# Moving the eight weight loads of a four-stage transformer kernel from SP's DMA queue to one issued by ScalarE

## The chip, the cores and the metric

One Trainium2 chip, all 8 NeuronCores, each with its own two of the 16 sequences; no core talks to another. Every core copies the same weights from device memory. The metric is the device time in microseconds of the slowest core. TensorE is called PE here, VectorE DVE, ScalarE ACT, GpSimd POOL and SyncE SP, as in the profile.

## The reference, cut to what matters

Four layers with a residual and a layer norm behind each, on x of 16 x 256 x 256 in float32:

```python
x = layernorm(x + selective_scan(x, A_log, D, x_proj_w, dt_proj_w, dt_proj_b))
x = layernorm(x + ternary_ffn(x, W_up, W_gate, W_down))     # 256 -> 1024 -> 256
x = layernorm(x + windowed_attention(x, w_qkv, w_out))      # 16 heads, window 64
x = layernorm(x + silu_ffn(x, w_gate, w_up, w_down))        # 256 -> 1024 -> 256
```

The scan is `h = exp(delta*A) * h + (delta*u) * B`, `y = sum over n of h * C`, over 256 steps with 16 states n. The ternary layer needs `scale = mean(|W|)` over a whole weight before it can round that weight to -scale, 0 or scale; so each of its three weights is read twice by the engines, first for the sum of sizes and then for the rounding.

## The kernel before

A core keeps its two sequences (j = 0 and 1) in SBUF throughout. The work of both is cut into pieces named `j.stage.kind.numbers`, with the stages P (projections), S (scan), A (ternary layer), B (attention) and C (last layer). One written-out list per engine (`ORDER_TEXT`, lines 45 to 138) gives the order in which that engine does its pieces; semaphores tie the lists together. Within a list nothing is reordered.

What the steps of the scan do, by piece:

- `P.bcproj` (ACT, L711) copies the projected rows of B and C to `bc_rows`, which lies in `o_ch`; `P.rows` (SP, L623) stores them to device memory; `S.C.n` and `S.B.n` (SP, L642) read two rows back, spread over all 128 partitions, into `cs`/`gate` (four slots for C) and `bs` (two slots for B). The reading loads wait for the store.
- `P.xproj`, `P.abs`, `P.exp`, `P.ln` (ACT, L708, L724, L729, L732) and `P.relu` make delta.
- `S.dA.i` (ACT, two activations at L741) makes exp(delta*A) for state i in one of three PSUM banks, so it waits for the scan of state i-3.
- `S.dbu.n` makes the scan's input for two states in one of four slots: on DVE with B spread by PE, or on POOL with B loaded (`0.S.dbu.2`, `0.S.dbu.5` and four of sequence 1, L485). The pieces `dbu` go strictly one after the other, whichever engine does them.
- `S.state.i` (DVE, L872) scans; `S.prod.n` (POOL nearly always, L494) multiplies by C; `S.sum.n` (PE, L1065) adds up.

The eight large loads are pieces of SP's list. `S.raw.n` (L614) brings the three weights of the ternary layer, 1024 KB each, to `w_raw`. `S.sizes.n` (ACT, L503) sums their sizes, `S.scales.n` (PE and DVE) makes the scale, `S.ternary.n` (ACT, L777 and L780) rounds. `S.weight.0` to `S.weight.4` (the helper `load`, L596) bring the weights of attention (`qkv_raw` 768 KB, `w_out` 256 KB) and of the last layer (`w_gate`, `w_up`, `w_down`, 1024 KB each). ACT reads `qkv_raw` in `S.qkv` (L784); PE waits for the other four ahead of `0.B.k`. SP's list begins

```
0.P.rows 0.S.raw.0 0.S.C.0 0.S.B.2 0.S.C.1 1.P.rows 0.S.C.2 0.S.raw.1 0.S.B.5 0.S.C.3 ...
```

Ahead of it SP issues x of both sequences (`x_ch`, L599), the projection weights (`w_xp`, `w_dt`) and the parameters (`par`), all L596. In ACT's list, before, stand

```
0.P.bcproj 0.P.xproj 0.P.abs 0.P.b_turn 0.P.exp 0.P.ln 1.P.bcproj 0.P.decay 1.P.xproj 0.S.dA.0
0.S.dA.1 0.S.sizes.0 0.S.dA.2 0.S.dA.3 0.S.dA.4 1.P.abs 1.P.relu ...
```

All pieces' waits are written with the piece (`Signal.wait`, L171); a wait that is an instruction of its own shows as ACTq, DVEq, POOLq, PEq or SPq. PE begins with eight matmuls that only warm it up (L1012). From stage A's second half on no load is in flight but four stores at the end.

Of the kernel before, what the change touches and what calls it, by code (L numbers as in the profile page):

```python
# [11 lines left out]
P = 128  # L12
D = 256
DH = D // P
# [6 lines left out]
EK = E // P  # L21
# [50 lines left out]
        1.C.down.1.0.2 1.C.down.1.0.3 1.C.down.1.1.0@1 1.C.down.1.1.1 1.C.down.1.1.2 1.C.down.1.1.3  # L72
    """,
    "act": """
        0.P.bcproj 0.P.xproj 0.P.abs 0.P.b_turn 0.P.exp 0.P.ln 1.P.bcproj 0.P.decay 1.P.xproj 0.S.dA.0
        0.S.dA.1 0.S.sizes.0 0.S.dA.2 0.S.dA.3 0.S.dA.4 1.P.abs 1.P.relu 0.S.dA.5 0.S.dA.6 0.S.dA.7 0.S.dA.8
        0.S.dA.9 1.P.exp 0.S.sizes.1 1.P.ln 0.S.dA.10 0.S.dA.11 1.P.b_turn 0.S.dA.12 0.S.ternary.0 0.S.dA.13
        0.S.dA.14 0.S.dA.15 0.S.sizes.2 1.S.dA.0 1.S.dA.1 0.S.ternary.1 1.S.dA.2 1.S.dA.3 1.S.dA.4
        0.S.ternary.2 1.S.dA.5 1.S.dA.6 1.S.dA.7 0.A.turn.0 0.A.ffn.0.0 0.S.qkv 0.A.ffn.0.1 0.A.ffn.0.2
        0.A.high.0 0.A.ffn.0.3 1.S.dA.8 0.A.ffn.0.4 1.S.dA.9 0.A.high.1 0.A.ffn.0.5 1.S.dA.10 1.S.dA.11  # L80
        0.A.ffn.0.6 1.S.dA.12 0.A.high.2 0.A.ffn.0.7 1.S.dA.13 1.S.dA.14 0.A.high.3 1.S.dA.15 0.B.turn.1
        1.S.high2.0 1.A.turn.0 0.B.k 0.B.q 1.A.ffn.0.0 1.A.ffn.0.1 1.S.high2.1 1.A.ffn.0.2 1.A.ffn.0.3
        1.A.high.0 1.A.ffn.0.4 1.A.ffn.0.5 0.B.score.0.0 1.A.ffn.0.6 1.A.ffn.0.7 1.A.high.2 0.B.score.0.1
# [46 lines left out]
        1.C.norm.3.0 1.C.norm.3.1  # L130
    """,
    "sp": """
        0.P.rows 0.S.raw.0 0.S.C.0 0.S.B.2 0.S.C.1 1.P.rows 0.S.C.2 0.S.raw.1 0.S.B.5 0.S.C.3 0.S.C.4
        0.S.raw.2 0.S.C.5 0.S.C.6 1.S.B.1 0.S.C.7 1.S.C.0 1.S.C.1 1.S.B.3 1.S.B.5 1.S.C.2 0.S.weight.0
        1.S.C.3 1.S.C.4 0.S.weight.1 1.S.B.7 0.S.weight.2 1.S.C.5 1.S.C.6 0.S.weight.3 1.S.C.7 0.S.weight.4
        0.C.store.0 0.C.store.1 1.C.store.0 1.C.store.1
    """,
}
# [35 lines left out]
def build(nc, xT, params, xprojT, dtT, wupT, wgateT, wdownT, wqkvT, woutT, wgT2, wuT2, wdT2, out):  # L174
# [3 lines left out]
    with ExitStack() as ctx:  # L178
        def sb(name, shape, dt=F32):
            return ctx.enter_context(nc.sbuf_tensor(name, shape, dt))  # L180
# [6 lines left out]
        w_out = sb("w_out", [P, DH, D])  # L187
# [5 lines left out]
        w2_raw = [sb(f"w_{name}2", shape) for name, shape in (("gate", [P, DH, E]), ("up", [P, DH, E]),  # L193
                                                              ("down", [P, EK, D]))]
# [90 lines left out]
        w_raw = nc.alloc_sbuf_tensor_at("w_raw", [P, 3, 2 * E], F32, offset=at_hidden)  # L285
        qkv_raw = nc.alloc_sbuf_tensor_at("qkv_raw", [P, DH, 3 * D], F32, offset=at_turned)
# [6 lines left out]
        def sem(name):  # L293
            return ctx.enter_context(nc.semaphore(name))
# [4 lines left out]
        s_load = [sem(f"loaded_{n}") for n in range(5)]  # L299
# [12 lines left out]
        s_raw = [sem(f"loaded_raw_{n}") for n in range(3)]  # L312
# [103 lines left out]
        def await_bank(number, *piece):  # L416

            held = holders(number)
            at = held.index(piece)
            if at:  # L420
                j, _, *before = held[at - 1]
                signal, count = freed(*before)
                signal.wait(nc.tensor, j, count)
            elif number in BANKS_DA:
                scn.wait(nc.tensor, SEQS - 1, NS)
            elif number == BANK_B:
                dbu.wait(nc.tensor, SEQS - 1, NP)
# [6 lines left out]
        def pieces(which, eng, piece, prepare=None):  # L434

            for j, stage, kind, *at in ORDERS[which]:
                if prepare and j == 0:
                    prepare((stage, kind, *at))
                if not shared(which, eng, j, stage, kind, *at):
                    piece(j, kind, *at)  # L440
# [152 lines left out]
        @block.sync  # L593
        def _(sp_):
            def load(dst, src, lot):
                sp_.dma_start(dst, src).then_inc(s_load[lot], 16)  # L596

            def rows_of(j):
                sp_.dma_start(x_ch[j][:], xT[:, j * T:(j + 1) * T].rearrange("(k p) t -> p k t", p=P)  # L599
                              ).then_inc(x_in[j], 16)  # L600

            rows_of(0)
            load(w_xp[:], xprojT.rearrange("(k p) e -> p k e", p=P), 0)
            load(w_dt[:], dtT, 1)
            load(par[:], params, 2)
            rows_of(1)
            weights = ((qkv_raw, wqkvT), (w_out, woutT), (w2_raw[0], wgT2), (w2_raw[1], wuT2), (w2_raw[2], wdT2))

            def piece(j, kind, *at):
                if kind == "raw":  # L610

                    n = at[0]
                    w, rows = ((wupT, DH), (wgateT, DH), (wdownT, EK))[n]
                    sp_.dma_start(w_raw[:, n, :].rearrange("p (k e) -> p k e", k=rows),  # L614
                                  w.rearrange("(k p) e -> p k e", p=P)).then_inc(s_raw[n], 16)
                elif kind == "weight":
                    n = at[0]
                    dst, w = weights[n]
                    load(dst[:], w.rearrange("(k p) e -> p k e", p=P), 4 if n == 0 else 3)
                elif kind == "rows":  # L620

                    bch.wait(sp_, j, 1)
                    sp_.dma_start(scratch[j], bc_rows[j]).then_inc(s_rows[j], 16)  # L623
                elif kind in ("B", "C"):

                    n = at[0]
                    sp_.wait_ge(s_rows[j], 16)
                    if kind == "C":
                        k = j * NP + n
                        slot, loaded, row = cs[k % SLOTS_C], c_in[k % SLOTS_C], NS  # L630
                        if k >= SLOTS_C:
                            ch.wait(sp_, (k - SLOTS_C) // NP, (k - SLOTS_C) % NP + 1)
                    else:
                        k = B_LOADED.index((j, n))
                        slot, loaded, row = bs[k % SLOTS_B], b_in[k % SLOTS_B], 0
                        if k >= SLOTS_B:
                            before, unit = B_LOADED[k - SLOTS_B]
                            dbu.wait(sp_, before, unit + 1)
                        if k == 1:
                            drm.wait(sp_, SEQS - 1, 1)  # L640
                            bcm.wait(sp_, SEQS - 1, 1)
                    sp_.dma_start(slot[:], scratch[j, row + 2 * n:row + 2 * n + 2].partition_broadcast(P)  # L642
                                  ).then_inc(loaded, 16)
                elif kind == "store":
                    t = at[0]
                    xn[3 + t].wait(sp_, j, 1)
                    sp_.dma_start(out[j * T + t * P:j * T + (t + 1) * P, :], x_tok[j][:, t]).then_inc(odma.sem, 16)

            pieces("sp", sp_, piece)
            odma.wait(sp_, SEQS - 1, 16 * TT)  # L650

# [41 lines left out]
        def _(act):  # L693
            act.preload_act_table_set("natural_log_exp_and_others")
            def prepare(part):
# [5 lines left out]
                elif part == ("B", "score", 0, 0):  # L701
                    act.wait_ge(s_const, CONST_ALL)

            def piece(j, kind, *at):
                if kind == "xproj":
                    drm.wait(act, j, 1)
                    dtp.wait(act, j - 1, 1)
                    act.activation(dr[:], bank(j, "P", kind)[:, 0:T], ACT.Copy).then_inc(drc.sem, 1)  # L708
# [39 lines left out]
                elif kind == "turn":  # L748

                    k = at[0]  # L750
# [5 lines left out]
                elif kind == "ffn":  # L756
                    f, e = at
                    ug[f].wait(act, j, e + 1)
                    if f == 0:
                        hd[f].wait(act, *((j, e - 1) if e >= 2 else (j - 1, EK - 1 + e)))  # L760
                        dst, scale = th[:, e % 2], half_s[:]
                    else:
# [3 lines left out]
                        dst, scale = th2[:, e // 2 % 2, e % 2], 0.5  # L766
# [4 lines left out]
                elif kind == "ternary":  # L771

                    n = at[0]
# [26 lines left out]
                elif kind == "score":  # L800
# [9 lines left out]
                    for n, h in enumerate(heads):  # L810
                        dst = P0[:, u % 2, h] if b == 0 else P1[:, u % 2, h, T - WIN:T]
# [4 lines left out]
                elif kind == "ptrans" and at[1] != 1:  # L816
# [4 lines left out]
                    dst = PT0[:, u % 2, 0:2] if b == 0 else PT1[:, u % 2]  # L821
                    act.activation(dst.rearrange("p a b -> p (a b)"), bank(j, "B", kind, u, b)[:], ACT.Copy
                                   ).then_inc(pta.sem, 1)
                elif kind == "rd":
# [3 lines left out]
                    act.activation(rd_ch[:], bank(j, "B", kind, g)[:, 0:T], ACT.Copy).then_inc(rdc.sem, 1)  # L828

            pieces("act", act, piece, prepare)  # L830

        @block.vector
# [426 lines left out]
```

## Time and profile before

| | us |
|---|---|
| median of 3 runs | 188.19 (187.07 to 189.49) |
| the profiled execution, its own time | 188.04 |
| its span on the slowest core, core 4 | 186.3 |
| spans of the eight cores | 183.8 to 186.3 |
| PE, DVE, ACT, POOL busy (core 4) | 149.2, 144.3, 124.8, 96.9 |

The span runs from the first to the last instruction of a core; the 1.7 us between 186.3 and 188.04 lie outside it. All traffic of the kernel is on one DMA queue, q1: 8656 packets and 14.54 MB. The digits in the strips of the profile are tenths of a slice of 4.66 us.

### The profile page before, as it was taken

The page shows a single profiled execution, that of the slowest core. Times are in us where ns is not written, and L with a number is a line of the kernel's source. Part 1 is how long each engine was busy: PE and PEld are TensorE (multiplying, and loading weights), DVE is VectorE, ACT ScalarE, POOL GpSimd, SP SyncE. Part 2 cuts the span into 40 slices and gives each one's busy share as a digit, 9 for nine tenths or more (in the row PEclk, how much of TensorE's full clock was granted, in tenths as well). Part 3 has the DMA queues.
Part 4 walks back from the last instruction along what each step waited for, and adds up shares of the span by engine and source line. Part 5 has one row for each costly group of instructions (what it writes and reads, how often), then busy time and mean ns, then how long its engine had stood idle before and what let it go on. Part 6 is the DMA issues. An engine that isn't in the chain of part 4 may idle for free.

```text
span 186.3 us, 3314 instructions; the slowest of 8 cores (183.8 to 186.3 us)
## 1 busy us (share of the span) xinstructions
PE 149.2 (80%) x1122; PEld 128.7 (69%) x1122; DVE 144.3 (77%) x278; ACT 124.8 (67%) x323; POOL 96.9 (52%) x71
## 2 busy tenths in 40 slices
PE   7855384274749942895999999999999999999990
PEld 2524283263649832884998796867879899999990
DVE  0188999879989999976489979596986767496853
ACT  2287989999986872405697988989897525445100
POOL 7303999985999994883786501127910033002021
PEclk9999879859969995798799999999999999999999
DMA  4599989571685996000000000000000000000011
GB/s 113 88 219 231 256 216 220 153 121 48 147 305 145 235 287 237 0 0 4 0 2 0 5 0 0 4 0 0 0 5 0 4 2 0 4 0 0 4 56 56
DMA packets 8672, 14.74 MB, mean 79 GB/s; under 512 B 784, under 2 KB 4560, under 8 KB 8656
## 3 DMA queue, kind: packets, MB, share of 16 engines
q1 hardware_dynamic: 8656, 14.54, 30.6%
q8 instruction: 9, 0.15, 0.3%
q14 instruction: 7, 0.06, 0.1%
HBM read 13.94 MB, written 0.59 MB: 78 GB/s over the span
## 4 chain that ended last, share of the span: by engine, by line
PE 56%; ACT 14%; DVE 13%; issue 7%; DMA 5%; POOL 3%; POOLq 0%; SPq 0%; DVEq 0%; ACTq 0%
PE ps L1035 27%; PE ps L1137 8%; ACT ps L741 6%; PE ps L1184 5%; DMA bs<-bc_rows 4%; PE ps L1209 3%; DVE hs L872 2%; PE ps L1065 2%; ACT w_raw L777 2%; PE ps L1171 2%; PE ps L1173 2%; PE ps L1172 2%; PE ps L1012 2%; PE ps L1104 2%; DVE x_tok L901 2%
## 5 line engine op out<-in xcount | busy, mean ns | idle before, releaser
L872 DVE TENSOR_TENSOR_SCAN hs<-ps,hs 128x512 f32<-128x512 f32 x24 | 28.4, 1210 | 1.8 <-ACT ps L741 1.7
L741 ACT ACTIVATE ps<-delta,A_neg 128x255 f32<-128x255 f32 x64 | 26.7, 462 | 4.5 <-DVE hs L872 4.3
L812 ACT ACTIVATE P<-ps,nb 128x128 f32<-128x128 f32 (+1 forms) x64 | 24.5, 412 | 2.0 <-DVE nb L975 1.4
L1065 PE MATMUL ps<-ident,hs 128*128 128x128 f32 x96 | 16.4, 330 | 9.0 <-POOL hs L494 9.0
L494 POOL TENSOR_TENSOR hs<-hs,cs 128x1024 f32<-128x1024 f32 x8 | 19.2, 2405 | 4.9 <-DVE hs L872 3.2
L1065 PEld LDWEIGHTS ps<-ident,hs 128*128 128x128 f32 x96 | 14.2, 174 | 9.7 <-POOL hs L494 9.7
L687 POOL TENSOR_TENSOR rstd<-var_eps,half_neg 128x2 f32<-128x2 f32 (+1 forms) x10 | 6.3, 635 | 24.1 <-DVE var_eps L895 23.8
L537 POOL TENSOR_TENSOR Kx<-k_parts,head 128x1024 fp32r<-128x1024 f32 x6 | 11.4, 1893 | 13.6 <-DVE k_parts L947 8.8
L1137 PE MATMUL ps<-w_down,h_lo 128*128 128x256 f32 x48 | 14.2, 315 | 4.6 <-DVE hid L930 4.1
L485 POOL TENSOR_TENSOR hs<-du,bs 128x1024 f32<-128x1024 f32 x4 | 9.5, 2368 | 12.5 <-DMA bs<-bc_rows 10.5
L923 DVE SCALAR_TENSOR_TENSOR th<-th,ps 128x256 f32<-128x256 f32 x32 | 13.1, 415 | 3.4 <-ACT gate L770 2.5
L768 ACT ACTIVATE th<-ps 128x256 f32<-128x256 f32 x16 | 6.2, 385 | 14.3 <-PE ps L1035 14.2
L975 DVE TENSOR_REDUCE nb<-ps 128x2 f32<-128x384 f32 (+1 forms) x24 | 13.8, 595 | 2.0 <-PE ps L1173 1.8
L812 ACT ACTIVATION_READ_ACCUMULATOR P<-ps,nb 128x1 f32 x64 | 14.3, 224 | 0.0
L1184 PE MATMUL ps<-ident,P 128*128 128x128 f32 x96 | 13.3, 275 | 0.2 <-DVE PT L982 0.2
L1137 PE MATMUL ps<-w_down,h_hi 128*128 128x256 f32 x48 | 13.4, 298 | 0.0
L1137 PEld LDWEIGHTS ps<-w_down,h_lo 128*128 128x128 f32 x48 | 9.9, 206 | 5.0 <-issue 4.2
L755 ACT ACTIVATE x_hi<-ps 128x512 fp32r<-128x512 f32 x6 | 3.6, 598 | 13.6 <-PE ps L1104 13.5
L1089 PE MATMUL ps<-ident,b_tok 128*128 128x128 f32 x40 | 7.2, 310 | 5.8 <-DVE hs L485 5.8
L1184 PEld LDWEIGHTS ps<-ident,P 128*128 128x128 f32 x96 | 11.0, 140 | 1.3 <-issue 0.6
L1035 PE MATMUL ps<-x_lo,w_up 128*128 128x256 f32 x32 | 9.3, 314 | 2.2 <-DVE hid L930 2.1
L485 DVE TENSOR_TENSOR hs<-du,ps 128x1024 f32<-128x1024 f32 x8 | 9.7, 1208 | 1.6 <-PE ps L1089 1.6
(177 smaller groups left out, 532.3 us busy)
## 6 DMA issues: line engine op xcount, KB each, us to landing
cs<-bc_rows SPq DMA_DIRECT2D x8, 256.0 KB, 7.0
gate<-bc_rows SPq DMA_DIRECT2D x8, 256.0 KB, 9.0
bs<-bc_rows SPq DMA_DIRECT2D x6, 256.0 KB, 6.8
w_raw<-wupT SPq DMA_DIRECT2D x1, 1024.0 KB, 8.3
w_raw<-wgateT SPq DMA_DIRECT2D x1, 1024.0 KB, 12.6
w_raw<-wdownT SPq DMA_DIRECT2D x1, 1024.0 KB, 11.2
w_gate<-wgT SPq DMA_DIRECT2D x1, 1024.0 KB, 9.4
w_up<-wuT SPq DMA_DIRECT2D x1, 1024.0 KB, 13.0
```

Source lines behind the costliest of these rows:

```text
L485: eng.tensor_tensor(hs_slots[g % STATES], du[j][:].unsqueeze(1).broadcast_to([P, 2, DH, T]), rows.unsqueeze(2).broadcast_to([P, 2, DH, T]) ...
L494: eng.tensor_tensor(hs_slots[g % STATES], hs_slots[g % STATES], cs[g % SLOTS_C][:].unsqueeze(2).broadcast_to([P, 2, DH, T]), ALU.mult).the ...
L537: eng.tensor_tensor(Kx[:, u % 2], k_parts[:, u].bitcast(F32).unsqueeze(1).broadcast_to([P, HU, T]), head[:].unsqueeze(2).broadcast_to([P, ...
L741: last = act.activation(dA[g % len(dA)][:, h, 1:], delta[j][:, h, 1:], ACT.Exp, scale=A_neg[:, h, i:i + 1])
L812: last = act.activation(dst, bank(j, "B", kind, u, b)[:, n * wid:(n + 1) * wid], ACT.Exp, bias=nb[:, u % 2, q, h:h + 1], accum_out=den[:, ...
L872: dve.tensor_tensor_scan(flat, dA[(j * NS + i) % len(dA)].rearrange("p h t -> p (h t)"), flat, 0.0, ALU.mult, ALU.add).then_inc(scn.sem, 1)
L923: dve.scalar_tensor_tensor(m, m, 1.0, pb[:, 0:T], ALU.add, ALU.mult).then_inc(mmd[f].sem, 1)
L975: dve.tensor_reduce(nb[:, u % 2, q, h0:h0 + n], bank(j, "B", kind, u, b)[:, :n * wid].rearrange("p (n w) -> p n w", n=n), AX.X, ALU.max, n ...
L1035: last = nc.tensor.matmul(dst, l, r, start=n == 0, stop=n == len(pairs) - 1)
L1065: last = nc.tensor.matmul(y[:, t * D + h * P:t * D + (h + 1) * P], hs_slots[(j * NP + n) % STATES][:, m, h, t * P:(t + 1) * P], ident[:], ...
L1137: last = nc.tensor.matmul(pb[:, 0:D], l, r, start=q == 0 and n == 0, stop=q == EK // 2 - 1 and n == len(terms) - 1)
L1184: last = nc.tensor.transpose(pb[:, n * P:(n + 1) * P], x, ident[:])
```

## The change

The eight pieces `S.raw.0` to `S.raw.2` and `S.weight.0` to `S.weight.4` leave SP's list and stand in ACT's, and ACT issues them with its own `dma_start`, so on a DMA queue of its own. Sources, targets, sizes and semaphores are the same; none of the eight has a wait of its own, before or after. The order of all other pieces is the same on every engine.

```diff
     "act": """
-        0.P.bcproj 0.P.xproj 0.P.abs 0.P.b_turn 0.P.exp 0.P.ln 1.P.bcproj 0.P.decay 1.P.xproj 0.S.dA.0
-        0.S.dA.1 0.S.sizes.0 0.S.dA.2 0.S.dA.3 0.S.dA.4 1.P.abs 1.P.relu 0.S.dA.5 0.S.dA.6 0.S.dA.7 0.S.dA.8
-        0.S.dA.9 1.P.exp 0.S.sizes.1 1.P.ln 0.S.dA.10 0.S.dA.11 1.P.b_turn 0.S.dA.12 0.S.ternary.0 0.S.dA.13
-        0.S.dA.14 0.S.dA.15 0.S.sizes.2 1.S.dA.0 1.S.dA.1 0.S.ternary.1 1.S.dA.2 1.S.dA.3 1.S.dA.4
-        0.S.ternary.2 1.S.dA.5 1.S.dA.6 1.S.dA.7 0.A.turn.0 0.A.ffn.0.0 0.S.qkv 0.A.ffn.0.1 0.A.ffn.0.2
-        0.A.high.0 0.A.ffn.0.3 1.S.dA.8 0.A.ffn.0.4 1.S.dA.9 0.A.high.1 0.A.ffn.0.5 1.S.dA.10 1.S.dA.11
+        0.P.bcproj 0.S.raw.0 0.P.xproj 0.P.abs 0.P.b_turn 0.P.exp 0.P.ln 1.P.bcproj 0.P.decay 1.P.xproj
+        0.S.dA.0 0.S.dA.1 0.S.sizes.0 0.S.dA.2 0.S.raw.1 0.S.dA.3 0.S.dA.4 1.P.abs 1.P.relu 0.S.dA.5
+        0.S.dA.6 0.S.dA.7 0.S.dA.8 0.S.dA.9 1.P.exp 0.S.sizes.1 1.P.ln 0.S.raw.2 0.S.dA.10 0.S.dA.11
+        1.P.b_turn 0.S.dA.12 0.S.ternary.0 0.S.dA.13 0.S.dA.14 0.S.dA.15 0.S.sizes.2 0.S.weight.0 1.S.dA.0
+        1.S.dA.1 0.S.ternary.1 1.S.dA.2 0.S.weight.1 1.S.dA.3 1.S.dA.4 0.S.ternary.2 1.S.dA.5 0.S.weight.2
+        1.S.dA.6 1.S.dA.7 0.A.turn.0 0.A.ffn.0.0 0.S.qkv 0.S.weight.3 0.A.ffn.0.1 0.A.ffn.0.2 0.A.high.0
+        0.A.ffn.0.3 0.S.weight.4 1.S.dA.8 0.A.ffn.0.4 1.S.dA.9 0.A.high.1 0.A.ffn.0.5 1.S.dA.10 1.S.dA.11
...
     "sp": """
-        0.P.rows 0.S.raw.0 0.S.C.0 0.S.B.2 0.S.C.1 1.P.rows 0.S.C.2 0.S.raw.1 0.S.B.5 0.S.C.3 0.S.C.4
-        0.S.raw.2 0.S.C.5 0.S.C.6 1.S.B.1 0.S.C.7 1.S.C.0 1.S.C.1 1.S.B.3 1.S.B.5 1.S.C.2 0.S.weight.0
-        1.S.C.3 1.S.C.4 0.S.weight.1 1.S.B.7 0.S.weight.2 1.S.C.5 1.S.C.6 0.S.weight.3 1.S.C.7 0.S.weight.4
+        0.P.rows 0.S.C.0 0.S.B.2 0.S.C.1 1.P.rows 0.S.C.2 0.S.B.5 0.S.C.3 0.S.C.4 0.S.C.5 0.S.C.6 1.S.B.1
+        0.S.C.7 1.S.C.0 1.S.C.1 1.S.B.3 1.S.B.5 1.S.C.2 1.S.C.3 1.S.C.4 1.S.B.7 1.S.C.5 1.S.C.6 1.S.C.7
         0.C.store.0 0.C.store.1 1.C.store.0 1.C.store.1
...
+                if kind == "raw":
+                    n = at[0]
+                    w, rows = ((wupT, DH), (wgateT, DH), (wdownT, EK))[n]
+                    act.dma_start(w_raw[:, n, :].rearrange("p (k e) -> p k e", k=rows),
+                                  w.rearrange("(k p) e -> p k e", p=P)).then_inc(s_raw[n], 16)
+                elif kind == "weight":
+                    n = at[0]
+                    dst, w = weights[n]
+                    act.dma_start(dst[:], w.rearrange("(k p) e -> p k e", p=P)).then_inc(s_load[4 if n == 0 else 3], 16)
```

## Rows read from the trace of the kernel before

**Rows 1.** The page, part 2, 40 slices of 4.66 us, core 4.

```profile
DVE  0188999879989999976489979596986767496853
ACT  2287989999986872405697988989897525445100
PEclk9999879859969995798799999999999999999999
DMA  4599989571685996000000000000000000000011
```

**Rows 2.** The chain of waits from 5 to 25 us: start, length, what.

```profile
6.42 1.70 DMA bc_rows<-o_ch
...
8.52 8.27 DMA bs<-bc_rows
...
16.96 2.34 POOL hs L485
19.30 2.32 POOL hs L494
...
21.67 1.53 PE ps L1065 x8
```

**Rows 3.** Timeline of ACT: start, length, instruction, idle time before it and its releaser.

```profile
6.02 0.37 ACT L711 ACTIVATE o_ch<-ps 32x256 f32<-32x256 f32 x1 [3.94 <-PE ps L1035]
7.08 0.39 ACT L708 ACTIVATE dr<-ps 128x256 f32<-128x256 f32 x1 [0.69 <-PE ps L1035]
...
15.13 1.91 ACT L503 ACTIVATE w_up<-w_raw 128x2048 fp32r<-128x2048 f32 x1 [1.54 <-DMA w_raw<-wupT]
...
17.04 2.45 ACT L741 ACTIVATE ps<-delta,A_neg 128x255 f32<-128x255 f32 x6
...
26.18 1.90 ACT L503 ACTIVATE w_gate<-w_raw 128x2048 fp32r<-128x2048 f32 x1
...
37.47 1.90 ACT L503 ACTIVATE w_down<-w_raw 128x2048 fp32r<-128x2048 f32 x1
```

**Rows 4.** Timeline of DVE, same columns.

```profile
6.85 0.17 DVE L838 TENSOR_SCALAR d_one<-par 128x2 f32<-128x2 f32 x1 [5.58 <-DMA par<-params]
...
18.00 2.34 DVE L872 TENSOR_TENSOR_SCAN hs<-ps,hs 128x512 f32<-128x512 f32 x2 [0.87 <-ACT ps L741]
20.25 1.20 DVE L485 TENSOR_TENSOR th<-du,ps 128x1024 f32<-128x1024 f32 x1
```

**Rows 5.** Timeline of SP's queue: start and length of each DMA issue.

```profile
0.81 0.44 SPq L599 DMA_DIRECT2D x_ch<-xT  x1
...
6.81 0.42 SPq L614 DMA_DIRECT2D w_raw<-wupT  x1
8.14 0.34 SPq L642 DMA_DIRECT2D cs<-bc_rows  x1
...
12.24 0.66 SPq L614 DMA_DIRECT2D w_raw<-wgateT  x1
```

**Rows 6.** Stretches: PE, PEld, DVE, ACT, POOL busy, granted clock, DMA share, GB/s.

```profile
1.00:2.00 1.00, 0.74 (x2) 0.28 (x3) 0.26 (x4) 1.00 (x1) 0.76 (x8) 1.00 0.02 6
2.00:3.00 1.00, 1.00 (x4) 0.35 (x3) 0.00 (x0) 0.08 (x1) 0.86 (x4) 1.00 0.76 260
...
8.00:13.00 5.00, 3.56 (x18) 1.92 (x16) 2.86 (x5) 4.09 (x12) 0.00 (x0) 1.00 0.89 166
...
17.00:26.00 9.00, 4.98 (x30) 4.39 (x29) 8.13 (x9) 8.48 (x23) 8.66 (x4) 0.81 0.94 223
26.00:34.00 8.00, 3.59 (x28) 2.88 (x27) 7.97 (x11) 7.97 (x13) 7.92 (x6) 1.00 0.96 231
...
84.00:178.00 94.00, 91.31 (x766) 81.39 (x767) 71.95 (x166) 64.75 (x213) 31.42 (x20) 0.98 0.01 2
```

**Rows 7.** The page, part 6: size and median us from issue to landing.

```profile
w_raw<-wupT SPq DMA_DIRECT2D x1, 1024.0 KB, 8.3
w_raw<-wgateT SPq DMA_DIRECT2D x1, 1024.0 KB, 12.6
w_raw<-wdownT SPq DMA_DIRECT2D x1, 1024.0 KB, 11.2
```

**Rows 8.** Instructions of line 722, ACT's wait for the parameters: times seen, first and last start.

```profile
L722 ACTq EVENT_SEMAPHORE  x2: 17/17/17, 7.1 to 17.2; - x2
```

More of the change, by code:

```diff
@@ L606, in _ @@
             rows_of(1)
-            weights = ((qkv_raw, wqkvT), (w_out, woutT), (w2_raw[0], wgT2), (w2_raw[1], wuT2), (w2_raw[2], wdT2))
             def piece(j, kind, *at):
[L610 to L620, printed above, removed]
+                if kind == "rows":
                     bch.wait(sp_, j, 1)
@@ L702, in prepare @@
                     act.wait_ge(s_const, CONST_ALL)
+            weights = ((qkv_raw, wqkvT), (w_out, woutT), (w2_raw[0], wgT2), (w2_raw[1], wuT2), (w2_raw[2], wdT2))
             def piece(j, kind, *at):
-                if kind == "xproj":
+                if kind == "raw":
[7 more added lines that the diff above has]
+                    act.dma_start(dst[:], w.rearrange("(k p) e -> p k e", p=P)).then_inc(s_load[4 if n == 0 else 3], 16)
+                elif kind == "xproj":
                     drm.wait(act, j, 1)
```

## The prediction

> **What bounds the kernel now.** I read the strips of the page first. The DMA engines are nearly full in slices 2 to 8 and empty from slice 16 on, DVE and ACT are full from slice 3 on, and later it is PE [rows 1]. From 84 to 178 us PE is busy 91.31 of 94 us at a granted clock of 0.98 [rows 6]: nothing there waits for a load, so whatever the front part gains or loses reaches the end undiminished, and only the first 55 us or so can give anything.
>
> Then the chain of waits. It says that the store of the B and C rows (1.70 us) and the load of `bs` behind it (8.27 us) lead to POOL's dbu at 16.96 and on through prod and sum to 23.2 us [rows 2]. Read alone, that promises several microseconds for a `bs` that doesn't stand behind 1024 KB of weights. So the third view is the engine that receives it. DVE's next step that needs POOL's dbu is its own dbu at 20.25, and POOL's ended at 16.96 + 2.34 = 19.30 [rows 2, 4]: there is 0.95 us of slack. What DVE really stood for is 0.87 us ahead of the scan at 18.00, released by ACT [rows 4]. And ACT was late because it stood 1.54 us ahead of `sizes.0` for the first raw load, which landed at 6.81 + 8.3 = 15.1 [rows 3, 5, 7]. The true bound of this stage is the landing of raw.0, by way of ACT and DVE; `bs` is a second path, 0.95 us behind.
>
> **The change part by part.** *When ACT issues.* ACT deals with its waits in order. The parameters had landed when DVE used them at 6.85, yet ACT's wait for them shows at 7.1, only when the activation before it, which waited for PE, had gone at 7.08 [rows 3, 4, 8]. I take it that a DMA in ACT's list stands in that order too. Then raw.0 goes at about 6.05, when bcproj has what it waits for (6.02 [rows 3]), in place of 6.81: -0.75 us. Once waits are met ACT deals with instructions ahead of its data path: its second wait of line 722 shows at 17.2, while the six activations listed ahead of it run from 17.04 to 19.5 [rows 3, 8]. So raw.1 goes when the wait of `sizes.0` is met, at about 15.2 (before: 12.24), and raw.2 with `sizes.1` and ln, at about 26.3.
>
> *Who shares with raw.0.* Until now C.0, B.2 and C.1 stood behind it. They are issued from 8.14 on [rows 5]; from issue to the first bytes the first load of all took about 1.2 us (0.81; the stretch from 1 to 2 us moves 6 GB/s, the next 260 [rows 6]), so they begin at about 9.5, while the whole stretch from 8 to 13 us moves 166 GB/s [rows 6]. By 9.5 raw.0 has some 0.2 MB, and 0.8 MB are still to come, against 0.77 MB of rows. How two queues share isn't in this trace, where all is on one. The bounds: the rows take nothing (0 us) or as much as raw.0 gets, 0.77 MB at 223 GB/s [rows 6], 3.5 us. If an engine takes a piece of each in turn, a piece is 2 KB of rows (256 KB over 128 partitions) against 4 KB of weight (one row of `wupT`), so the rows take half of what raw.0 gets: 0.4 MB at a rate near 250 GB/s, +1.6 us. I take that. Sum: raw.0 lands 1.6 - 0.75 = 0.85 us later, at about 15.9, with bounds of -0.75 and +2.75.
>
> In the Trainium skill, the page DMA: Bandwidth & Descriptors (Queues, rings and completion order) says that each DMA engine takes turns between the queues it has work for, a packet at a time; no run here shows it yet. Its section Issuing engines are not separate DMA queues speaks against the change: loads issued by several engines run on the same 16 DMA engines, so a second queue saves only issue time. By that rule the bytes of this stage would take as long as before, and the rows above, with the engines near full, agree that no bandwidth is free here.
>
> *What the delay costs.* ACT and DVE both wait there now, so a later raw.0 costs one for one: +0.85 us. An earlier one gains at most 0.87, the whole of DVE's idle time [rows 4].
>
> *bs.* It lands about 0.8 to 2.5 us sooner, since the same bytes began 0.75 sooner and raw.1 is out of the way. Worth 0: DVE's dbu at 20.25 isn't waiting for it, and moves only with DVE's scans. Without it the second path would still be 0.95 us behind; with raw.0 later it is further behind.
>
> *raw.1 and raw.2.* raw.1 has from 15.2 to 26.18, 11 us; raw.2 from 26.3 to 37.47, again 11 us [rows 3]. They took 12.6 and 11.2 us, but in a queue behind up to 1.3 MB of other loads [rows 7]. From 15.2 on, raw.1 and the four row loads in flight or due are 2 MB; at 223 GB/s that is 9 us, so it lands by 24.5 at the latest, 1.7 us ahead. For raw.2, 1 MB and three row loads at 231 GB/s are 7.6 us [rows 6], landing at about 35.5, 2 us ahead. Cost 0; if that cover is gone, ACT waits, and DVE behind it. The five `weight` loads go a few microseconds earlier or later than before, and are used long after landing: 0.
>
> *The issue itself.* It holds SP's queue for 0.34 to 0.66 us, 0.44 mostly [rows 5]. On ACT eight of them are 3.5 us, at worst all on the path. Seven stand behind activations of 0.8 to 2 us that are already on their way, and raw.0 in the 0.69 us for which ACT waits for PE anyway [rows 3]: 0. SP loses eight issues, and with them nothing that anyone waits for.
>
> *Sum.* 188.04 (the profiled execution) + 0.85 = 188.9. That execution lies 0.15 under the median of the three runs, so I forecast 189.0 for the median. The change is within what can't be told from none: a measurement of this kernel tells about 2%, or 3.8 us.
>
> **The rivals.** *First: ACT issues raw.0 at the very start, and it delays x.* If a DMA does not stay behind a waiting activation, raw.0 goes at about 0.9 us, together with `x_ch` and `w_xp`. It then shares with them in the 2 to 4 us where DMA already moves 260 GB/s [rows 6], and is 1 MB against 0.4 MB. A megabyte at 166 to 223 GB/s is 4.7 to 6.3 us; if the most of it goes in between, PE's first real matmul, ready behind the warm-up only 0.5 us or so after its data, comes 2 to 5.5 us later, say 3.9. Back come the 0.87 us of DVE, since raw.0 is then early: 188.2 + 3.9 - 0.9 = 191.2. It decides as soon as raw.0 is issued ahead of the landing of `w_xp`. Against it speaks the in-order wait of line 722 [rows 8], which is a wait, though, and not a DMA. The Trainium skill speaks for it: the page Advanced Engine Details and Errata (Sequencer Loop) has engine instructions wait for their semaphores in a queue while control instructions are started at once.
>
> *Second: faster.* Arbitration favours the queue that came first, or the 0.75 us earlier start counts more than the sharing: raw.0 at 14.4 or sooner, `bs` sooner as well, DVE's 0.87 us gone: 187.3. If the chain of waits is right against my reading and `bs` is worth its time, more: up to the 4 us by which it could land sooner, 184.2. For it speaks the chain; against it, DVE's slack [rows 2, 4].
>
> *Third: raw.1 or raw.2 lands late.* With 12.6 and 11.2 us as before, from 15.2 and 26.3 [rows 7], they land at 27.8 and 37.5, ACT waits 1.6 us ahead of `sizes.1`: 188.2 + 0.85 + 1.6 = 190.6.
>
> *Fourth: the issues aren't hidden on ACT.* Those from raw.1 to weight.2, five at 0.44, fall where ACT is full: 189.0 + 2.2 = 191.2.
>
> *Fifth: nothing at all changes,* as ACT issues when SP did: 188.2. It is inside the forecast's own range.
>
> **How the numbers follow.** The forecast (with the fifth) 0.46, own range 187.9 to 190.2; first rival 0.27; second 0.14, of which 0.04 for more than 2%; third 0.08; fourth 0.05. Range: 187.2 (second rival) to 192.0 (the first with somewhat more than its middle). Slower by over 2%, above 191.95: the upper quarter to half of the first rival, and third and fourth together, 0.12. Faster by over 2%, under 184.4: 0.04. Within 2%: 0.84.
>
> **What would show it.** Right: an issue of `w_raw<-wupT` on ACT's queue at about 6.1, ACT's `sizes.0` (L503) starting at 15.5 to 16.5 behind that DMA, DVE's idle time ahead of its third scan grown to 1.5 us or so, POOL's dbu before 16.5, no wait of ACT for a DMA at `sizes.1` and `sizes.2`, and the stretch of PE at the end unchanged. Wrong: an issue at about 1 us and bcproj later than 6.02 by microseconds (first rival); `sizes.0` before 15 and no idle time of DVE (second); ACT waiting for `w_raw` near 26 or 37 (third); gaps of 0.4 us between activations behind an issue (fourth).

## The result, and the profile after

The changed kernel takes 194.95 us (median of 4 runs, 193.06 to 195.82) against 188.8 us for the kernel before, run beside it (4 runs, 187.07 to 189.49). The ratio is 1.031, 95% interval 1.019 to 1.043: slower, and outside the range that was forecast (187.2 to 192.0); by its interval the loss can be a little under 2%. Ratios in this document leave out the executions in which the cores of a die, or one of them, ran visibly longer at a lower clock (the one at 195.82 here); medians and ranges have them in. The profiled execution took 193.06 us. Its slowest core, 7, has a span of 191.3 us against 186.3 before. All line numbers of the changed kernel from L708 on are one higher than before.

The list of the cores' spans already says that this is not one smooth delay:

```profile
core 0: 185.1 us, clock 0.942
core 1: 191.1 us, clock 0.911
core 2: 191.1 us, clock 0.916
core 3: 188.4 us, clock 0.900
core 4: 184.7 us, clock 0.917
core 5: 191.3 us, clock 0.910
core 6: 185.9 us, clock 0.927
core 7: 191.3 us, clock 0.911
```

Four cores are near 191, three stand where the cores of before stood (183.8 to 186.3), one is between. The further views in this section are of core 7. The timeline of ACT answers to [rows 3] and [rows 8]: start, length, instruction, idle time before it and who ended it.

```profile
6.85 0.37 ACT L712 ACTIVATE o_ch<-ps 32x256 f32<-32x256 f32 x1 [4.76 <-PE ps L1036]
6.85 0.43 ACTq L700 DMA_DIRECT2D w_raw<-wupT  x1
...
13.32 0.37 ACTq L700 DMA_DIRECT2D w_raw<-wgateT  x1
13.32 1.26 ACT L742 ACTIVATE ps<-delta,A_neg 128x255 f32<-128x255 f32 x3
14.52 1.90 ACT L503 ACTIVATE w_up<-w_raw 128x2048 fp32r<-128x2048 f32 x1
...
28.60 0.87 ACT L742 ACTIVATE ps<-delta,A_neg 128x255 f32<-128x255 f32 x2 [6.40 <-DVE hs L873]
```

The issue of raw.0 starts with bcproj, at 6.85, and not at 0.9. `sizes.0` (L503) starts at 14.52 without any wait. What grew is further on: 6.40 us of idle time, ended by DVE. The chain of waits of the same core answers to [rows 2]:

```profile
7.24 5.86 DMA bc_rows<-o_ch
...
13.12 0.33 SPq L631
...
13.50 10.11 DMA bs<-bc_rows
...
23.78 2.34 POOL hs L485
26.12 2.31 POOL hs L494
...
28.48 1.97 PE ps L1066 x8
30.44 0.32 PE ps L1076 x2
30.76 1.05 PE ps L1090 x4
```

It has the same members as before, with other sizes. The 32 KB store of the rows, issued 0.39 us behind raw.0, takes 5.86 us in place of 1.70. `bs` behind it takes 10.11 us in place of 8.27, and is issued at 13.50 where it went at 8.52. POOL's dbu starts at 23.78 in place of 16.96. The 6.82 us between are 4.16 of the store, 1.84 of `bs`, and 0.82 of bcproj, which starts at 6.85 in place of 6.02. The last of these is hardly the change's: this core issues no large load before it, and in the runs below that have raw.0 behind the store (e1, e4, e9, e10) bcproj starts anywhere from 5.5 to 6.7 us. DVE's timeline, beside [rows 4]:

```profile
16.89 3.44 DVE L873 TENSOR_TENSOR_SCAN hs<-ps,hs 128x512 f32<-128x512 f32 x3
26.21 1.22 DVE L485 TENSOR_TENSOR th<-du,ps 128x1024 f32<-128x1024 f32 x1 [5.87 <-issue]
...
31.95 1.22 DVE L485 TENSOR_TENSOR hs<-du,ps 128x1024 f32<-128x1024 f32 x1 [1.16 <-PE ps L1090]
```

"issue" names no releaser, but POOL's 23.78 + 2.34 = 26.12 is 0.09 us ahead of that start: DVE waited for POOL's dbu. Before, it used that dbu at 20.25 with no wait, 0.95 us after it was there. So POOL's 6.82 us of delay, less 0.95 of slack, are the 5.87 us of idle time, give or take the 0.09 us of such hand-offs.

The page's part 6, beside [rows 7], has the big loads themselves taking less time from issue to landing:

```profile
w_raw<-wupT ACTq DMA_DIRECT2D x1, 1024.0 KB, 6.4
w_raw<-wgateT ACTq DMA_DIRECT2D x1, 1024.0 KB, 10.1
w_raw<-wdownT ACTq DMA_DIRECT2D x1, 1024.0 KB, 6.7
```

raw.0 took 6.4 us (8.3 before) and landed at 6.85 + 6.4 = 13.25, raw.1 landed at 13.32 + 10.1 = 23.4. Both landed sooner than before (15.1 and 24.8); raw.2 did not: issued at 32.29 instead of 22.05, as all of ACT's work was late by then, it landed at 39.0 and not at 33.3. What stayed behind on SP's queue came later, and that was what someone waited for. The shorter times are not the work of the second queue: with raw.0 ahead of the store on one queue (e2) it took 5.4 to 6.5 us.

### The profile page after: what moved, and what is told of

It reads as the page before. It is cut to its first block, busy times and chain, and to the rows that moved or that the text cites. A ratio compares the mean times of both kernels' runs of the same rounds, so it can differ in the third digit from the quotient of the medians.

```text
span 191.3 us, 3314 instructions; the slowest of 8 cores (184.7 to 191.3 us)
## 1 busy us (share of the span) xinstructions
PE 150.8 (79%) x1122; PEld 130.0 (68%) x1122; DVE 144.6 (76%) x278; ACT 125.2 (65%) x323; POOL 97.1 (51%) x71
## 4 chain that ended last, share of the span: by engine, by line
PE 56%; DVE 16%; DMA 8%; issue 8%; ACT 6%; POOL 4%; POOLq 0%; DVEq 0%; SPq 0%; ACTq 0%
PE ps L1036 24%; PE ps L1138 10%; DMA bs<-bc_rows 5%; PE ps L1185 5%; DMA bc_rows<-o_ch 3%; PE ps L1210 3%; DVE hs L873 3%; PE ps L1066 3%; DVE hs L485 2%; POOL hs L485 2%; PE ps L1172 2%; PE ps L1174 2%; PE ps L1173 2%; PE ps L1013 2%; ACT ps L742 2%
## 5 line engine op out<-in xcount | busy, mean ns | idle before, releaser
L1066 PE MATMUL ps<-ident,hs 128*128 128x128 f32 x96 | 17.1, 339 | 12.9 <-POOL hs L494 12.9
L1066 PEld LDWEIGHTS ps<-ident,hs 128*128 128x128 f32 x96 | 14.9, 180 | 13.6 <-POOL hs L494 13.6
L1138 PE MATMUL ps<-w_down,h_lo 128*128 128x256 f32 x48 | 14.7, 323 | 3.8 <-DVE hid L931 3.8
L537 POOL TENSOR_TENSOR Kx<-k_parts,head 128x1024 fp32r<-128x1024 f32 x6 | 11.4, 1898 | 12.3 <-DVE k_parts L948 7.6
L924 DVE SCALAR_TENSOR_TENSOR th<-th,ps 128x256 f32<-128x256 f32 x32 | 13.2, 414 | 3.1 <-ACT gate L771 2.5
L769 ACT ACTIVATE th<-ps 128x256 f32<-128x256 f32 x16 | 6.2, 385 | 14.3 <-PE ps L1036 14.2
L1185 PE MATMUL ps<-ident,P 128*128 128x128 f32 x96 | 13.2, 275 | 0.2 <-DVE PT L983 0.2
L1138 PEld LDWEIGHTS ps<-w_down,h_lo 128*128 128x128 f32 x48 | 10.3, 214 | 4.4 <-issue 4.1
L1090 PE MATMUL ps<-ident,b_tok 128*128 128x128 f32 x40 | 8.1, 338 | 6.1 <-DVE hs L485 6.1
## 6 DMA issues: line engine op xcount, KB each, us to landing
w_raw<-wgateT ACTq DMA_DIRECT2D x1, 1024.0 KB, 10.1
```

Source lines behind the costliest of these rows:

```text
L537: eng.tensor_tensor(Kx[:, u % 2], k_parts[:, u].bitcast(F32).unsqueeze(1).broadcast_to([P, HU, T]), head[:].unsqueeze(2).broadcast_to([P, ...
L924: dve.scalar_tensor_tensor(m, m, 1.0, pb[:, 0:T], ALU.add, ALU.mult).then_inc(mmd[f].sem, 1)
L1066: last = nc.tensor.matmul(y[:, t * D + h * P:t * D + (h + 1) * P], hs_slots[(j * NP + n) % STATES][:, m, h, t * P:(t + 1) * P], ident[:], ...
L1138: last = nc.tensor.matmul(pb[:, 0:D], l, r, start=q == 0 and n == 0, stop=q == EK // 2 - 1 and n == len(terms) - 1)
L1185: last = nc.tensor.transpose(pb[:, n * P:(n + 1) * P], x, ident[:])
```

## The experiments

Two theories stood against each other at first. *The order:* the store of the rows, and `bs` after it, wait because a 1024 KB load was issued just ahead of them, on whichever queue. *The queue:* two queues with work at once slow each other, or ACT's issues hurt. Ratios below are against the kernel before on the same chip, with 95% intervals.

**raw.0 behind the store again (e1).** ACT's list only; raw.0 is issued with what xproj waits for, 0.67 us after the store.

```diff
-        0.P.bcproj 0.S.raw.0 0.P.xproj 0.P.abs
+        0.P.bcproj 0.P.xproj 0.S.raw.0 0.P.abs
```

> raw.0 stands one piece later in ACT's list, behind xproj (7.1 us in the trace of before), so it is issued after the store of the B and C rows (6.4 us); all eight weight loads stay on ACT's queue. Theory 1 (order of arrival: a DMA engine works off what an earlier DMA brought to it before it turns to a later one, whichever queue each is on): the store lands within 2.5 us of its issue, C.0 and B.2 as before or sooner (B.2 landed by 17.5 us), no idle time of DVE over 1 us ahead of its dbu near 20 us, all cores within 183 to 187 us, time 0.985 to 1.005 of before. Rival (two queues in flight slow each small transfer, in whatever order they come): the store still takes over 4 us, B.2 lands after 20 us in some cores, time over 1.015 of before.

Measured: 188.46 us, ratio 1.006 (1.003 to 1.009). Chain of waits of its slowest core, 3:

```profile
6.05 1.51 DMA bc_rows<-o_ch
...
7.96 9.12 DMA bs<-bc_rows
...
17.26 2.35 POOL hs L485
```

The store takes 1.51 us and POOL starts at 17.26, with all eight loads still on ACT's queue. Moving one DMA past another by less than a microsecond takes away four fifths of the loss. What was expected of the store held; the numbers were just missed: 1.006 against 1.005 at most, and spans up to 188.3 against 187. The rest looked like the third rival; core 6's timeline of ACT:

```profile
26.30 0.37 ACTq L700 DMA_DIRECT2D w_raw<-wdownT  x1
...
40.26 1.91 ACT L503 ACTIVATE w_down<-w_raw 128x2048 fp32r<-128x2048 f32 x1 [2.60 <-DMA w_raw<-wdownT]
```

raw.2 is issued at 26.30 and ACT waits 2.60 us for it. Three more cores wait 1.47 to 1.53 us. The four have spans of 186.4 to 187.6; three of the four others stand at 184.6 to 185.0. The slowest core of all, 3 (188.3), waits for neither raw.1 nor raw.2, and ACT's table load behind the scan starts there at 55.04, against 55.37 in core 4 before: what it lost, it lost later, and why is open.

**The same order on one queue (e2).** The kernel before; only SP's list changes, and raw.0 waits for what the store waits for.

```diff
-        0.P.rows 0.S.raw.0 0.S.C.0 0.S.B.2
+        0.S.raw.0 0.P.rows 0.S.C.0 0.S.B.2
...
                 if kind == "raw":
...
+                    if n == 0:
+                        bch.wait(sp_, j, 1)
```

> The kernel before, all loads on SP's queue, with raw.0 ahead of the store of the rows in SP's list (it waits for bcproj as the store does). One queue, the order of the changed kernel. Theory 1: the store lands 5 to 7 us after its issue, behind raw.0, C.0 and B.2 are issued near 13 us, but B.2 ahead of raw.1, so it lands by about 18 to 19 us in every core; DVE stands 0.5 to 2 us ahead of its dbu near 20 us; time 1.000 to 1.010 of before. Rival (the second queue is the cause): the store lands in under 3 us, time within 0.5% of before.

Measured: 190.25 us, ratio 1.018 (1.013 to 1.023). Chain of waits of its slowest core, 4:

```profile
7.13 0.38 SPq L616
...
7.55 5.84 DMA bc_rows<-o_ch
...
13.80 5.68 DMA bs<-bc_rows
...
19.65 2.34 POOL hs L485
```

5.84 us for the store with no second queue at all: for the store the order is the cause, and the queue is not. The store is as expected, and the time over what was expected (1.010 at most). But the loss is 1.8%, not 3.1%, and `bs` takes 5.68 us where core 7 of after had 10.11. There had to be a second step.

**raw.0 alone on ACT (e3).** Both lists and the code of one load; raw.1, raw.2 and the weights are issued by SP as before.

> Of the eight loads raw.0 alone is on ACT's queue, where the change has it; the other seven are in SP's list at their places of before. Theory 1: the store lands 5 to 6 us after its issue as in the changed kernel, but raw.1 stands behind B.2 in SP's list, so B.2 lands by 19 us in every core; the time is 1.000 to 1.012 of before, and the two groups of cores (185 and 191 us) are gone. If the store's delay by itself is the whole loss, the time is 1.03 of before as in the changed kernel.

Measured: 190.31 us, ratio 1.016 (1.012 to 1.020). The store takes 6.22 us in the slowest core, 6, and its `bs` lets POOL start at 20.00. It is e2's result with raw.0 on the other queue, so again the order alone; the time is again a little over what was expected (1.012 at most). Over the eight cores `bs` takes 3.5 to 6.3 us, POOL starts at 16.1 to 20.0, and the spans are 183.8 to 187.8: the loss is that of the cores where `bs` is slow too. Why it differs so between cores is open.

**All but raw.0 on ACT (e4).** raw.0 is back in SP's list, behind the store.

> raw.0 is back in SP's list behind the store; the other seven loads are on ACT's queue, where the change has them. Theory 1: store and B.2 as before (B.2 is issued near 8.5 us, 4.8 us ahead of raw.1), raw.1 lands before ACT wants it; time 0.99 to 1.005 of before. Rival (a second queue or the issues on ACT cost by themselves): 1.01 to 1.03 of before.

Measured: 190.11 us (188.2 to 193.4), ratio 1.012 (1.006 to 1.018). The front part is as before, yet it isn't free: the theory's range ended at 1.005, and the time lies in that of its rival, which e9 takes up. ACT of its slowest core, 0:

```profile
26.50 1.91 ACT L503 ACTIVATE w_gate<-w_raw 128x2048 fp32r<-128x2048 f32 x1 [0.74 <-DMA w_raw<-wgateT]
26.51 0.38 ACTq L712 DMA_DIRECT2D w_raw<-wdownT  x1
40.78 1.91 ACT L503 ACTIVATE w_down<-w_raw 128x2048 fp32r<-128x2048 f32 x1 [2.91 <-DMA w_raw<-wdownT]
```

raw.2 landed 14.2 us after its issue. Before, no core waits for raw.1 or raw.2 [rows 3 for core 4]. Over the cores raw.2 is issued about 4 us later than before and takes 8.7 to 14.2 us instead of 8.2 to 11.2. Core 0 has a span of 188.1, the seven others 184.2 to 185.4. So moving these two can cost 3 us in a core, where nothing else has made ACT late already; whether by the later issue or by the second queue is open.

**raw.1 back on SP (e5).** The kernel after, with raw.1 alone in SP's list, behind C.2 as before. This is for the second step: in after, raw.1 is issued when raw.0 has landed, and the store lands at the same moment.

> The changed kernel with raw.1 alone back in SP's list at its place of before, so behind B.2 and C.1; raw.0, raw.2 and the five weight loads stay on ACT. Theory (the loss is two steps: the store lands behind raw.0, and B.2 then lands behind raw.1 where raw.1 was issued 0.2 us ahead of it): the first step stays, the second goes; B.2 lands 4 to 6.5 us after its issue in every core in place of about 10, no span over 189 us, time as with raw.0 alone on ACT, 1.012 to 1.020 of before. Rival (raw.1's place doesn't matter, the delayed store is all): 1.025 to 1.035 of before, with B.2 landing after 23 us in some cores.

Measured: 190.6 us, ratio 1.014 (1.010 to 1.019). Its slowest core, 6:

```profile
7.14 6.63 DMA bc_rows<-o_ch
...
14.17 5.63 DMA bs<-bc_rows
```

The first step is there, and `bs` takes 5.63 us (3.7 to 6.1 in the others); the group of cores near 191 is gone (184.0 to 189.1). By the ratios alone the two kernels only just part (1.019 is the upper bound here and the lower one of after).

What shows the second step is the cores of after itself: in core 7 of after raw.1 goes at 13.32, `bs` at 13.50, and `bs` lands at 13.50 + 10.11 = 23.61, just behind raw.1's 23.4. In core 0 SP came first, and the same two DMAs went the other way:

```profile
12.67 0.43 SPq L631 DMA_DIRECT2D bs<-bc_rows  x1
...
12.81 0.37 ACTq L700 DMA_DIRECT2D w_raw<-wgateT  x1
...
18.09 2.34 POOL L485 TENSOR_TENSOR hs<-du,bs 128x1024 f32<-128x1024 f32 x1 [11.68 <-DMA bs<-bc_rows]
```

POOL starts at 18.09 and the span is 185.1 us. Who is first by 0.2 us decides over 5 us.

In all four cores near 191 raw.1 was first by 0.16 to 0.19 us, and `bs` took 9.7 to 10.3 us; in the other four `bs` was first, by 0.14 to 0.72 us, and took 5.0 to 6.5. It is a near tie because SP issues `bs` when the store has landed and ACT issues raw.1 when raw.0 has, and in six cores these landings are about 0.2 us apart. In cores 3 and 6 the store landed 0.6 and 1.0 us ahead; in cores 0 and 4 ACT was still at earlier pieces when raw.0 landed, and issued raw.1 0.35 us later.

**How does a DMA that came later wait? (e6, e7)** If the engines serve what was issued first, whatever its queue, the store waits for all of raw.0 and should land at the same time however much later it is issued. If they take turns between queues by whole loads, it should wait for one engine's share of the load in progress, and two half loads should let it in between. e6 is the kernel after with the store held back by one more wait; e7 is e6 with raw.0 as two loads of 512 KB.

```diff
                     bch.wait(sp_, j, 1)
+                    if j == 0:
+                        drc.wait(sp_, j, 1)
...
+                        for k in range(rows):
+                            act.dma_start(dst[:, k], src[:, k]).then_inc(s_raw[n], 16)
```

> The changed kernel with the first store of the rows held back until xproj has been copied too, about 1 us, so that the store is issued some 1.4 us after raw.0. It is the base for the next run. By either theory of how the engines share, the store still lands within 0.5 us of raw.0's landing, near 13 us: 5 to 5.5 us after its issue.

> As the run before, and raw.0 is two loads of 512 KB, issued one right after the other on ACT's queue, both ahead of the store. Theory A (an engine works strictly in the order in which DMAs came, across queues): the store still lands with the second half, near 13 us. Theory B (an engine takes turns between queues, but a turn is a whole share of one DMA): the store lands behind the first half, 2 to 3 us sooner, near 10 to 11 us, and the second half lands later than raw.0 did.

Measured, one run each: 193.24 us and 194.13 us. In e6's core 5 raw.0 is issued at 5.96 and takes 6.6 us, the store goes at 7.49 and takes 5.25, so it lands at 12.74, 0.2 us behind raw.0, as in all eight cores. In e7, core 6, the chain of waits has

```profile
7.16 6.60 DMA bc_rows<-o_ch
```

and ACT's timeline, with the two halves as one group,

```profile
5.63 0.87 ACTq L705 DMA_DIRECT2D w_raw<-wupT  x2
13.62 1.91 ACT L503 ACTIVATE w_up<-w_raw 128x2048 fp32r<-128x2048 f32 x1 [0.42 <-DMA w_raw<-wupT]
```

The store lands at 13.76 and the second half of raw.0 at about 13.6, when ACT's wait ends: halving let nothing through sooner. The DMA queues of this core from 7.16 to 10.3 us (q10 is ACT's queue, q1 SP's) say the same; more than the half of 512 KB had gone, and nothing of the store:

```profile
q10 hardware_dynamic: 178, 0.68, 99.0%
```

Taking turns by whole loads is out.

In e7 28 of the store's 48 records (the trace has one for each packet) lie ahead of 11.5 us, by when ACT's queue had moved 0.88 of the 1.01 MB that it moves from 7.16 us on. A load ends with 16 records of 4 bytes, and in all eight cores the first record of the store starts within 0.01 us of the first of those 16 of the second half (10.35 us in core 6). That reads as an engine that goes on to the store when it is through with its share of raw.0, the last engine setting the landing. The records don't name their engine, so this is inferred, and whether the engines keep the order or whatever hands them their work is not shown.

In after, where the store came 0.39 us behind and not 1.5, the order is less strict. The view of the DMA queues of after, core 7, from 7.24 to 11.4 us has none of the store:

```profile
q10 hardware_dynamic: 151, 0.62, 48.8%
```

and from 11.4 to 13.2 us:

```profile
DMA packets 169, 0.46 MB, mean 257 GB/s; under 512 B 32, under 2 KB 64, under 8 KB 169
...
q10 hardware_dynamic: 121, 0.43, 58.5%
q1 hardware_dynamic: 48, 0.03, 5.6%
```

The columns are packets, MB and their share of 16 engines. The store's 0.03 MB run when raw.0 is nearly done, though the store was issued 4 us earlier; its first record starts at 11.80 us, 0.56 us ahead of the first of the 16 that end raw.0.

The Trainium skill, DMA: Bandwidth & Descriptors (Queues, rings and completion order), has each engine take turns between the queues it has work for, a packet at a time; here the small store got no such turn until the 1024 KB load was nearly done, and in e7 not even between its two halves. The same section says that a completion signal is written only after every earlier write of its DMA engine, across its queues. By that rule alone the store would land about with raw.0, as it does (13.10 and 13.25 in core 7); the 48 records show that here its data came late too.

**raw.0 at the start, on one queue (e8).** The kernel before, with raw.0 first in SP's list and no wait, in the hope that it is done when the store comes.

> The kernel before, one queue, with raw.0 ahead of the store in SP's list and without any wait, so that it is issued at about 3.2 us, right behind the loads of x and of the projection weights. By the order of arrival x and the projection weights land as before (bcproj within 0.3 us of before), raw.0 lands near 9 to 10 us, the store (issued near 6.4) 0.2 us behind it, C.0 and B.2 start near 10 us with nothing in front of them and B.2 lands by 14 us in place of 17. DVE has no idle time near 18 us. Time 0.99 to 1.0 of before. If raw.0 slows the start instead, bcproj is over 1 us late and the time 1.005 to 1.02.

Measured: 189.53 us, ratio 1.010 (1.006 to 1.013); a miss. raw.0, issued at 3.3 us, shares with the first loads and takes 8.3 us in the slowest core, 7, so the store at 5.98 still waits 5.72 us and POOL starts at 18.75. It lands within 0.2 us behind raw.0 although it was issued 2.7 us after it. The late start of bcproj that would have meant a slowed start did not come: it starts at 5.6 to 6.7 us over the cores, within what the other runs have. That does not test the forecast's first rival, in which raw.0 goes at 0.9 us, beside x and `w_xp`; here it stands behind their loads.

**Only the five weights on ACT (e9), and raw.2 earlier (e10).** e9 is the kernel before with the five `weight` loads moved. e10 is e1 with raw.2 seven places earlier in ACT's list:

```diff
-        0.S.dA.5 0.S.dA.6 0.S.dA.7 0.S.dA.8 0.S.dA.9 1.P.exp 0.S.sizes.1 1.P.ln 0.S.raw.2
+        0.S.dA.5 0.S.raw.2 0.S.dA.6 0.S.dA.7 0.S.dA.8 0.S.dA.9 1.P.exp 0.S.sizes.1 1.P.ln
```

> The kernel before with only the five `weight` loads on ScalarE's queue; all three raw loads stay on SyncE's list where they were. Theory (the loss is made ahead of 50 us, by the raw loads' place among the row loads): nothing that moves matters here, ratio 0.995 to 1.005, the span of no core over 187.5 or so, no wait of ACT for a DMA after sizes.0 and no gaps between its activations near 44 to 62 us. Rival (a second queue, or issues on ScalarE, cost something by themselves): five issues at 0.44 us would be 2.2 us, ratio 1.01.

> The kernel after with raw.0 behind xproj (as in e1) and raw.2 ahead of 0.S.dA.6 in ScalarE's list, so that it is issued some 3 to 5 us sooner, near 20 to 22 us. Theory (what e1 had left over, 0.6%, is the late raw.2 in four cores): raw.2 lands before 35 everywhere, ACT no longer waits for it near 38 to 40 us, DVE's idle time of 3 to 4 us near 42 to 44 is gone, ratio 0.995 to 1.003. Rival (raw.2 is late because of the bytes ahead of it, not its issue): ACT still waits over 1 us in some core, ratio as e1, 1.004 to 1.009; or raw.2, issued ahead of C and B loads, makes one of those late, seen as a new wait of POOL or DVE near 25 to 30 us.

Measured: e9 ratio 1.000 (0.998 to 1.003). Five of the eight loads can change their queue, and be issued by ACT, without a cost that the ratio shows, so issues on ACT are not what e4 paid for. They come behind the three raw loads; whether two queues at work among the row loads cost something for raw.1 and raw.2 is not tested by it. e10: 188.39 us, ratio 1.008 (1.005 to 1.010), no better than e1: the theory's number missed, and its rival's (1.004 to 1.009) fits. No core waits for raw.2 any more, but raw.2, issued at 18 to 20 us, now runs beside raw.1; core 2:

```profile
14.51 0.38 ACTq L700 DMA_DIRECT2D w_raw<-wgateT  x1
19.64 0.38 ACTq L700 DMA_DIRECT2D w_raw<-wdownT  x1
26.77 1.92 ACT L503 ACTIVATE w_gate<-w_raw 128x2048 fp32r<-128x2048 f32 x1 [1.12 <-DMA w_raw<-wgateT]
```

Three cores wait 0.66 to 1.12 us for raw.1, about as in e1 (three cores, 0.81 to 0.98 us). So the waits for raw.2 are gone and the ratio is no better: what makes the last 0.6 to 0.8% stays open, the more so as the profiled run of e10 has no core above 186.6 us.

## Why the prediction was wrong, step by step

The forecast was 189.0 us, and no rival went over 191.2; none of them had the path that was taken.

*The bound now.* The second path was read rightly, and it explains the result: `bs` was 0.95 us behind the first path, and the delay of 6.82 us came out as 5.87 us of idle time of DVE. The first path, the landing of raw.0, is the bound of core 4 (cores 1 to 3 wait there too, for less): before, `sizes.0` does not wait for raw.0 in cores 0, 5, 6 and 7, and core 6 has a span of 186.2 all the same.

*When ACT issues.* Right in order: raw.0 goes with bcproj (6.85 and 6.85), raw.1 with the wait of `sizes.0`. The first rival's early issue at 0.9 us did not happen. That raw.0 goes at 6.85 and not at 6.05 is the later start of bcproj in that core. One detail matters more than it seemed: raw.1 goes when raw.0 has landed (13.25; issue at 13.32), and not at 15.2.

*Who shares with raw.0.* This is the step that failed. It said that C.0, B.2 and C.1 "are issued from 8.14 on" and share with raw.0. That took the store ahead of them at its 1.70 us [rows 2], and so put its delay at nothing, without a reason. But the change turns the order of raw.0 and the store round, and the store, on which every row load hangs, then takes 5 to 6 us. No row load shares with raw.0, so it takes 5.6 to 6.9 us over the eight cores (5.5 to 8.3 before) and lands at 13.3 us at the latest, not 0.85 us after 15.1, and the row loads go at 13.12 instead of 8.14. Both signs were wrong, and the term of 1.6 us for the sharing fell away. In [rows 2, 5], before, raw.0 went 0.39 us behind the store (6.81 against 6.42), and `bs`, issued behind raw.0, took 8.27 us for a quarter of the bytes [rows 2]. So the order's price, at least within one queue, was there to be read.

*`bs`.* "Lands about 0.8 to 2.5 us sooner", worth 0. It lands 6.8 us later in core 7 (0.8 of it the later start). Two parts, by the runs: the store behind raw.0 is 1.4 to 1.8% (e2, e3 and e5), and raw.1 ahead of `bs` makes up the rest to 3.1% by setting four cores back another 5 us (e5 against after).

*raw.1 and raw.2.* In after no core waits for them, since all of ACT's work comes later by more; what raw.1 costs there, it costs `bs`. With the front part repaired the third rival's waits appear: up to 2.9 us for raw.2 in e1 and e4. What they cost is not shown, as e10 takes away those for raw.2 and is no faster than e1.

*The issue itself.* Right: 0.37 to 0.44 us each, with no gap in ACT's work, and e9 at 1.000. The fourth rival is out; for raw.1 and raw.2, which e9 leaves on SP, by the timeline alone.

*The end of the kernel.* Right in the main, but not undiminished. DVE's dbu is 5.96 us later (26.21 against 20.25), ACT's table load behind the scan 6.17 us (61.54 against 55.37), and the span is 5.0 us longer. In between 1.16 us were added behind PE and about 0.95 came back; behind 55 us another 1.2 came back.

## What to carry to other kernels

When a DMA is moved to another engine's queue, what changes first is its place in time among all DMAs; in every run here a small transfer issued a few tenths of a microsecond behind a large one took about the large one's time, on the same queue or another. So find the small DMAs on which others hang (a store that is read back), and see to it that no large load can be issued just ahead of them, also by a wait that happens to end at the same moment. A second queue moved only the bytes that nobody waited for: the five weights were free (1.000), and every variant that put a raw load on ACT's queue and was measured more than once lost 0.6 to 3.1%.

## What the runs showed of the hardware that was not expected

- A 32 KB store issued 0.4 us behind a 1024 KB load took 5.86 us on another queue and 5.84 us on the same one, against 1.5 to 1.8 us ahead of it (eight cores before). Issued 1.5 us behind, it still landed 0.2 us after the load, in eight cores of eight; cutting the load into two halves, issued one after the other, changed nothing.
- Who is first by 0.2 us is worth 4 to 5 us: in after `bs` took 9.7 to 10.3 us behind raw.1, and 5.0 to 6.5 us ahead of it. In e6 and e7 raw.1 was first in 15 cores of 16, mostly by 0.5 us, and `bs` took 7.0 to 10.1 us; in the one other it took 5.1, and that core's span, 185.9, is the shortest of the 16.
- A late DMA also shows in TensorE's clock. In after, PE stood idle 9.84 us ahead of 28.48, and the granted clock was 0.71 from 17 to 26 us and 0.50 (1.2 GHz) from 26 to 34 us, where before it was 0.81 and 1.00 [rows 6]:

```profile
17.00:26.00 9.00, 1.51 (x12) 1.35 (x12) 3.34 (x3) 5.08 (x13) 2.22 (x1) 0.71 0.77 233
26.00:34.00 8.00, 5.52 (x26) 5.16 (x27) 6.63 (x6) 4.92 (x9) 7.40 (x5) 0.50 0.31 103
90.00:183.00 93.00, 90.09 (x770) 79.92 (x768) 72.33 (x166) 64.78 (x213) 31.59 (x21) 1.00 0.01 2
```

  In the stretch from 26 to 34 us the clock was 0.50 to 0.58 in the four cores near 191 and 0.71 to 0.94 in the other four. The eight transposes of POOL's result took 1.97 us in place of 1.53 [rows 2], and DVE waited 1.16 us for PE, where core 4 before has no such wait. In the long stretch at the end the clock was 1.00 in place of 0.98, and a part of the delay came back there; how much of it is due to the clock was not tested.
